# A second x buffer, other orders of the work, weights folded after the first keys, and reciprocals as a power on GpSimd

## The edit

`SCHEDULE` and the orders within a step of TensorE, ScalarE and VectorE are new. A second buffer `xres` holds the x group for the projection; `xT` is loaded again after key and value, `xres` after the projection. The weights are folded between the first keys and round 0 (`prepare_weights`), from buffers of their own instead of `kx[2]`; GpSimd zeroes `kx[2]`. The reciprocal of the first sums moves from VectorE to GpSimd as a power with the exponent minus one, ahead of the distances.

```diff
 
 PARTS = 3
 SCHEDULE = {
-    1: [('acc', 0, -1, 0), ('acc', 0, -1, 1), ('acc', 0, -1, 2), ('ff2', 0, -1, 0)],
-    3: [('attT', 1, -1, 0), ('var', 0, -1, 2)],
-    5: [('proj', 1, -1, 0)],
-    6: [('value', 0, 0, 0)],
-    7: [('key', 1, 0, 0)],
-    8: [('value', 1, 0, 0), ('var', 1, -1, 1)],
-    9: [('attT', 2, -2, 0)],
-    10: [('proj', 2, -2, 0)],
-    11: [('var', 2, -2, 1)],
-    14: [('value', 2, -1, 0)],
-    15: [('ff1', 2, -2, 0)],
-    16: [('key', 2, -1, 0), ('ff1', 2, -2, 1)],
-    17: [('ff1', 2, -2, 2)],
-    18: [('acc', 2, -2, 0)],
-    19: [('acc', 2, -2, 1)],
-    20: [('ff1', 2, -2, 3)],
-    21: [('acc', 2, -2, 2)],
-    22: [('ff2', 2, -2, 0)],
-    24: [('attT', 0, 0, 0)],
-    25: [('var', 2, -2, 2)],
-    27: [('proj', 0, 0, 0)],
-    28: [('var', 0, 0, 1)],
-    30: [('key', 0, 1, 0)],
-    32: [('ff1', 0, 0, 0), ('ff1', 0, 0, 1)],
-    34: [('ff1', 0, 0, 2), ('ff1', 0, 0, 3)],
+    0: [('acc', 0, -1, 0)],
+    1: [('acc', 0, -1, 1)],
+    2: [('attT', 1, -1, 0)],
+    3: [('acc', 0, -1, 2)],
+    4: [('value', 0, 0, 0)],
+    6: [('ff2', 0, -1, 0)],
+    7: [('var', 0, -1, 2), ('key', 1, 0, 0)],
+    10: [('proj', 1, -1, 0), ('value', 1, 0, 0), ('var', 1, -1, 1), ('attT', 2, -2, 0)],
+    12: [('proj', 2, -2, 0)],
+    13: [('var', 2, -2, 1)],
+    15: [('value', 2, -1, 0), ('key', 2, -1, 0)],
+    16: [('ff1', 2, -2, 0), ('ff1', 2, -2, 1)],
+    17: [('ff1', 2, -2, 2), ('acc', 2, -2, 0), ('acc', 2, -2, 1)],
+    21: [('ff1', 2, -2, 3)],
+    22: [('acc', 2, -2, 2)],
+    23: [('ff2', 2, -2, 0)],
+    25: [('var', 2, -2, 2), ('key', 0, 1, 0)],
+    27: [('attT', 0, 0, 0)],
+    28: [('proj', 0, 0, 0)],
+    29: [('var', 0, 0, 1)],
+    32: [('ff1', 0, 0, 0), ('ff1', 0, 0, 1), ('ff1', 0, 0, 2), ('ff1', 0, 0, 3)],
 }
 NORMED = ("proj", "ff2")
 ORDER = [job for part in sorted(SCHEDULE) for job in SCHEDULE[part]]
...
     return layer, d - (layer == 2), r % TB
 
 
-def rounds(eng, step):
+def rounds(eng, step, rest=None):
+
 
     for i in range(FIRST_ROUND, LOOP_FROM):
+        if i == 0 and rest:
+            rest()
         for r in range(STEPS):
             step(i, r)
     with eng.Fori(LOOP_FROM, LOOP_TO) as i:
...
         small = sb("small", [P, 4])
 
         xT = sb("xT", [P, 2, TOK])
+        xres = sb("xres", [P, 2, TOK])
         x1T = sb("x1T", [P, TOK])
         xfT = sb("xfT", [P, TOK])
         yT = sb("yT", [P, TOK])
...
             sp.dma_start(ge[:], gumbel.rearrange("l h s c -> (l h) s c")).then_inc(loaded, 16)
             sp.dma_start(al[:], alphas.rearrange("l h s c -> (l h) s c")).then_inc(loaded, 16)
             sp.dma_start(xT[:, 0], x_groups[0][0]).then_inc(x_loaded[0], 16)
-            sp.dma_start(oWn[:], oW).then_inc(weights_loaded, 16)
-            sp.dma_start(w2n[:], w2).then_inc(weights_loaded, 16)
-            sp.dma_start(cols[:], vectors).then_inc(weights_loaded, 16)
-            for dst, a in ((kWT, kW), (vWT, vW), (w1T, w1), (b1c, b1)):
+            sp.dma_start(kWT[:], kW).then_inc(keys_loaded, 16)
+            sp.dma_start(cols[:], vectors).then_inc(keys_loaded, 16)
+            sp.dma_start(gam[:, 0, :], gammas.rearrange("l h a b -> (l h a b)").partition_broadcast(P)).then_inc(gammas_loaded, 16)
+            for dst, a in ((vWT, vW), (w1n, w1), (oWn, oW), (w2n, w2), (b1c, b1)):
                 sp.dma_start(dst[:], a).then_inc(weights_loaded, 16)
-            sp.dma_start(gam[:, 0, :], gammas.rearrange("l h a b -> (l h a b)").partition_broadcast(P)).then_inc(gammas_loaded, 16)
 
             def step(i, r):
                 for part in range(PARTS * r, PARTS * r + PARTS):
                     for _, kind, layer, c, _ in jobs_in(part, 1):
+                        if kind == "value" and layer < 2 and exists(i, c) and exists(i, c + 1):
+
+                            sp.wait_ge(ready["key"], job_count(i, "key", layer, c))
+                            sp.wait_ge(ready["value"], job_count(i, "value", layer, c))
+                            sp.dma_start(xT[:, layer], x_groups[layer][i + (c + 1)]).then_inc(x_loaded[layer], 16)
                         if kind == "proj" and layer < 2 and exists(i, c) and exists(i, c + 1):
 
                             sp.wait_ge(ready["proj"], job_count(i, "proj", layer, c))
-                            sp.dma_start(xT[:, layer], x_groups[layer][i + (c + 1)]).then_inc(x_loaded[layer], 16)
+                            sp.dma_start(xres[:, layer], x_groups[layer][i + (c + 1)]).then_inc(xres_loaded[layer], 16)
                         if kind == "key" and exists(i, c):
 
                             sp.wait_ge(done["key"], job_count(i, "key", layer, c))
-                            if first(i, c):
+                            if first(i, c) and layer < 2:
                                 sp.wait_ge(layer_zeroed, layer + 1)
+                            if first(i, c) and layer == 2:
+                                sp.wait_ge(last_zeroed, 1)
                             for h in range(H):
                                 rows = slice(h * DK, (h + 1) * DK)
                                 sp.dma_start(kx[layer][rows, h, :], kh[rows, layer, :]).then_inc(kx_filled[layer], 16)
...
-            pe.wait_ge(setup_pool, CENTRE_DONE)
-            pe.wait_ge(weights_loaded, WEIGHT_LOADS * 16)
-            centred_transposes(psJ[2], [oWn[:, l, :] for l in range(L)])
...
-                centred_transposes(psJ[n], [w2n[:, n, c * P:(c + 1) * P] for c in range(FC)])
...
-            pe.wait_ge(wT_done, WT_DONE)
+            def prepare_weights():
+                pe.wait_ge(setup_pool, CENTRE_DONE)
+                pe.wait_ge(keys_loaded, 32)
+                pe.wait_ge(weights_loaded, WEIGHT_LOADS * 16)
+                pe.wait_ge(done["key"], 1)
+                centred_transposes(psJ[2], [oWn[:, l, :] for l in range(L)])
+                for n in range(2):
+                    centred_transposes(psJ[n], [w2n[:, n, c * P:(c + 1) * P] for c in range(FC)])
...
+                           [(w1n[:, n, k * P:(k + 1) * P], slice(at + k, at + k + 1), cols[:, B1, l:l + 1]) for k in range(FC)])
+                nc.tensor.matmul(psT[:, TOK - 1:TOK], identf[:], cols[:, HKB, 0:1], start=True, stop=True).then_inc(wT_ready, 1)
+                pe.wait_ge(wT_done, WT_DONE)
+                pe.wait_ge(folded, FOLDS)
...
                         pe.wait_ge(scaled, norm_no(i, 1, c, 1) + 1)
                         src = x1T[:]
                     else:
+                        if layer == 0 and first(i, c):
+                            pe.wait_ge(keys_loaded, 32)
                         pe.wait_ge(x_loaded[layer], line(i, 16, 16 * (c + 1)))
                         src = xT[:, layer]
-                    nc.tensor.matmul(dst[:], kWT[:, layer], src, start=True, stop=True).then_inc(ready[kind], 1)
+                    nc.tensor.matmul(dst[:], kWg[:] if layer == 2 else kWT[:, layer], src, start=True, stop=True).then_inc(ready[kind], 1)
                 elif kind == "value":
                     if layer == 2:
                         pe.wait_ge(scaled, norm_no(i, 0, c, 2) + 1)
...
                     transposes(dst, [att[:, layer, t, :] for t in range(TB)], ready[kind])
                 elif kind == "proj":
 
-                    nc.tensor.matmul(dst[:], centre_g[:, 1] if layer == 2 else centre[:], x1T[:] if layer == 2 else xT[:, layer],
+                    if layer < 2:
+                        pe.wait_ge(xres_loaded[layer], line(i, 16, 16 * (c + 1)))
+                    nc.tensor.matmul(dst[:], centre_g[:, 1] if layer == 2 else centre[:], x1T[:] if layer == 2 else xres[:, layer],
                                      start=True, stop=False)
                     pe.wait_ge(done["attT"], count("attT"))
                     if layer == 2:
...
 
             def step(i, r):
                 jobs(i, PARTS * r)
+                stage(i, r, 1, causal)
                 stage(i, r, 3, logitsT)
                 jobs(i, PARTS * r + 1)
-                stage(i, r, 1, causal)
                 stage(i, r, -1, scores)
+                stage(i, r, 3, weighted)
                 jobs(i, PARTS * r + 2)
-                stage(i, r, 3, weighted)
-
-            rounds(pe, step)
+
+            rounds(pe, step, prepare_weights)
 
 
         @block.scalar
...
             act.wait_ge(setup_dve, MASK_ROWS)
             nc.scalar.dma_start(bass.AP(skew.tensor, 0, [[S * (SKEW + 1), L * H], [SKEW + 1, S], [1, SKEW]]),
                                 hidden[:].unsqueeze(1).to_broadcast([L * H, S, SKEW])).then_inc(skew_written, 16)
+            act.wait_ge(keys_loaded, 32)
+            nc.scalar.mul(hkb[:, 0:2], cols[:, HKB, 0:2], 0.5).then_inc(setup_act, 1)
             act.wait_ge(gammas_loaded, 16)
             nc.scalar.activation(gam[:, 1, :], gam[:, 0, :], ACT.Abs).then_inc(setup_act, 1)
-            act.wait_ge(setup_act, 2)
+            act.wait_ge(setup_act, 3)
             nc.scalar.activation(gam[:, 2, :], gam[:, 1, :], ACT.Exp, scale=-1.0).then_inc(setup_act, 1)
```

(138 more changed lines are left out.)

## What the kernel has to compute

```python
def attention(q, k, v, src_mask, dam, zero_pad, gammas):
    scores = jnp.einsum('bhqd,bhkd->bhqk', q, k) / math.sqrt(dk)
    sc = jax.nn.softmax(jnp.where(dam[None], scores, NEG), axis=-1)
    sc = sc * smb.astype(sc.dtype) * damb.astype(sc.dtype)
    distcum = jnp.cumsum(sc, axis=-1)
    disttot = jnp.sum(sc, axis=-1, keepdims=True)
    dist = jnp.sqrt(jnp.clip((disttot - distcum) * pos[None, None], 0.0, None))
    te = jnp.clip(jnp.exp(dist * -jax.nn.softplus(gammas)[None]), 1e-05, 100000.0)
    scores = scores * te
    ...
    scores = jax.nn.softmax(scores, axis=-1)
    ...
    return jnp.einsum('bhqk,bhkd->bhqd', scores, v)

def transformer_layer(bmask, query, key, values, apply_pos, p):
    ...
    x = layernorm(query + att @ p['oW'].T + p['ob'], p['ln1_g'], p['ln1_b'])
    if apply_pos:
        ff = jax.nn.relu(x @ p['w1'].T + p['b1']) @ p['w2'].T + p['b2']
        x = layernorm(x + ff, p['ln2_g'], p['ln2_b'])
    return x

y = transformer_layer(1, ctx_1024, ctx_1024, ctx_1024, True, P(0))
x = transformer_layer(1, x, x, x, False, P(1))
x = transformer_layer(0, x, x, y, True, P(2))
```

## Baseline

| what | before |
| --- | --- |
| time, median of 3 executions (us) | 1237.03 (1236.67 to 1237.08) |
| the profiled execution's own time (us) | 1237.03 |
| its span in the trace (us) | 1235.3 |
| TensorE matmuls, busy (us, share of the span) | 1085.4 (88%) |
| VectorE busy | 1004.8 (81%) |
| ScalarE busy | 936.7 (76%) |
| GpSimd busy | 762.7 (62%) |
| granted TensorE clock, mean | 0.96 |
| chain that ended last: TensorE, VectorE, "issue", ScalarE | 56%, 20%, 12%, 6% |
| from 600 to 1140 us: TensorE, VectorE, ScalarE, GpSimd busy (us of 540) | 500.09, 472.52, 444.02, 359.23 |

### Its profile

How to read it: one execution, slowest core, us unless ns; L and a number is a source line. 1 busy time by engine, 2 the same in 40 slices (tenths; PEclk the granted TensorE clock), 3 DMA queues, 4 the chain that set the end, 5 groups by cost and what they waited for, 6 DMA issues and landing times.

```text
span 1235.3 us, 21633 instructions
## 1 busy us (share of the span) xinstructions
PE 1085.4 (88%) x6654; PEld 524.9 (42%) x6654; DVE 1004.8 (81%) x1849; ACT 936.7 (76%) x1653; POOL 762.7 (62%) x609
## 2 busy tenths in 40 slices
PE   3677799999999999999999989999999999998856
PEld 3243344444444444444444444444444444444422
DVE  5666979888897988889897988889798888989360
ACT  2465788787978888787888878798888888787642
POOL 4363866667575766766576666757576676757250
PEclk8679999999999999999999999999999999999966
DMA  5000010100010000000000010001000001000000
GB/s 125 16 13 22 20 24 10 34 17 25 20 31 17 25 21 14 25 26 25 17 27 24 9 34 17 25 19 32 17 25 22 12 26 27 26 18 18 5 13 9
DMA packets 25109, 28.87 MB, mean 23 GB/s; under 512 B 10564, under 2 KB 12532, under 8 KB 25076
## 3 DMA queue, kind: packets, MB, share of 16 engines
q1 hardware_dynamic: 20424, 26.89, 8.0%
q10 hardware_dynamic: 4652, 1.57, 0.7%
HBM read 10.87 MB, written 4.98 MB: 13 GB/s over the span
## 4 chain that ended last, share of the span: by engine, by line
PE 56%; DVE 20%; issue 12%; ACT 6%; DMA 2%; SPq 2%; POOL 1%; DVEq 0%; POOLq 0%; ACTq 0%
PE psS L442 10%; PE psJ L521 9%; PE psJ L512 9%; PE psO L468 5%; DVE W L776 4%; PE psT L397 4%; DVE E L751 4%; DVE W L759 3%; PE psS L439 3%; DVE neg L744 3%; PE psJ L493 2%; PE psJ L519 2%; PE psJ L485 2%; PE psJ L501 2%; DVE neg L780 2%
## 5 line engine op out<-in xcount | busy, mean ns | idle before, releaser
L924 POOL TENSOR_TENSOR W<-W,rden 128x512 f32<-128x512 f32 x192 | 201.4, 1049 | 255.5 <-DVE rden L769 255.3
L917 POOL TENSOR_TENSOR W<-W,decay 128x512 f32<-128x512 f32 x192 | 244.3, 1272 | 161.0 <-DVE W L759 161.0
L928 POOL TENSOR_TENSOR W<-W,neg 128x512 f32<-128x512 f32 x192 | 316.1, 1646 | 11.4 <-DVE neg L780 11.4
L759 DVE TENSOR_TENSOR_SCAN W<-E,keep 128x512 f32<-128x512 f32 x192 | 267.3, 1392 | 8.3 <-ACT E L593 7.9
L442 PE MATMUL psS<-kx,kh 128*64 128x512 f32 x768 | 213.6, 635 | 0.0
L744 DVE TENSOR_REDUCE neg<-psS 128x8 f32<-128x512 f32 x192 | 129.0, 672 | 96.6 <-PE psS L442 96.5
L593 ACT ACTIVATE E<-E 128x512 f32<-128x512 f32 x192 | 120.2, 626 | 66.0 <-DVE E L751 65.6
L468 PEld LDWEIGHTS psO<-vx,PT 128*64 128x64 f32 x3072 | 116.1, 141 | 126.3 <-issue 109.5
L598 ACT ACTIVATE W<-W,small 128x512 f32<-128x512 f32 x192 | 138.0, 719 | 35.0 <-POOL W L924 34.9
L776 DVE SCALAR_TENSOR_TENSOR W<-W,psS 128x512 f32<-128x512 f32 x192 | 129.5, 674 | 13.3 <-ACT W L609 13.3
L512 PE MATMUL psJ<-xfT,w1T 128*128 128x512 f32 x256 | 132.8, 623 | 3.7 <-DVE xfT L820 3.7
(11 more groups left out here) (102 smaller groups left out, 1396.0 us busy)
## 6 DMA issues: line engine op xcount, KB each, us to landing
kx<-kh SPq DMA_DIRECT2D x384, 32.0 KB, 1.9
xT<-in_ctx SPq DMA_DIRECT2D x16, 256.0 KB, 2.6
xT<-in_x SPq DMA_DIRECT2D x16, 256.0 KB, 2.7
out<-outT SPq DMA_DIRECT2D x16, 256.0 KB, 2.0
skew<-hidden ACTq DMA_DIRECT2D x1, 768.0 KB
hT<-skew ACTq DMA_DIRECT2D x2, 384.0 KB, 5.5
kx<-in_L_xattn_w SPq DMA_DIRECT2D x1, 512.0 KB, 4.1
w1T<-in_L_xattn_w SPq DMA_DIRECT2D x1, 512.0 KB, 5.8
```

Of the source, the lines that this page charges most:

```text
L759: nc.vector.tensor_tensor_scan(W[t][:, ::-1], E[t][:, 1:H * S + 1][:, ::-1], keep[:, BMASK[layer]][:, ::-1], 0.0, ALU.add, ALU.mult).then_ ...
L917: nc.gpsimd.tensor_tensor(W[t][:], W[t][:], decay[:, layer], ALU.mult).then_inc(decay_done, 1)
L924: nc.gpsimd.tensor_tensor(per_head(W[t][:]), per_head(W[t][:]), over_keys(rden1[:, t]), ALU.mult).then_inc(dist_done, 1)
L928: nc.gpsimd.tensor_tensor(per_head(W[t][:]), per_head(W[t][:]), over_keys(neg2[:, t]), ALU.add).then_inc(shift2_done, 1)
```

## Timing with the edit

The edit cost 2.0% of the run time.

| what | before | after |
| --- | --- | --- |
| time, median (us) | 1236.85 (4 runs beside it) | 1260.7 (1258.81 to 1262.36, 4 runs) |
| ratio to before, 95% interval | | 1.0197 (1.0174 to 1.0221) |
| span of the profiled execution (us) | 1235.3 | 1260.4 |
| TensorE, VectorE busy (us) | 1085.4, 1004.8 | 1076.3, 977.0 |
| ScalarE, GpSimd busy (us) | 936.7, 762.7 | 935.8, 1087.8 |

The account below looks back on a forecast made before the run. The prediction took TensorE to bound the kernel, with VectorE close behind. From 1237 us it took 21 (x buffer), 5 (reciprocal off VectorE) and 2 (start), giving 1209 us, between 1188 and 1236.

Parts of the forecast that it names:

- has room for a small power: GpSimd: three instructions take 3.97 of a tile's 5.9 us, so it can take the reciprocal as a power.
- The rival with a slow power: GpSimd: a 2 us power makes 5.97 us a tile, 1256 us in all; slower by over 0.2% had chance 0.10.
- the term: VectorE: the reciprocal leaves, 23 us of its chain; with a fifth of the chain of waits, some 5 us come back.
- The second x buffer: TensorE mid-run: key matmuls no longer wait 32 us for the next x group; 21 us counted as gain.
- two thirds: Share of TensorE's 32 us of x waits kept as gain, 21 us, since other waits take some of the place.
- The start: First scores some 9 us earlier, but TensorE's folding, about 10 us, precedes the second tile and holds the first exponential; 2 us left.

## Afterwards

### Why the prediction was wrong

The kernel was forecast at 1209 us, faster by 2.3%, and became slower, 1260.7 us in place of 1236.85. The main cause is the reciprocal of the first sums as a power with exponent minus one on GpSimd: 1646 ns for 128x8 elements, once for each tile. With the reciprocal put back on VectorE and all else as changed the kernel takes 1195.56 us, ratio to before 0.9648 (0.9608 to 0.9688). So the power turns a gain of 3.5% into a loss of 2.0%, 65 us.

**The step that failed: GpSimd "has room for a small power".** The room was counted as a tile's 5.9 us less the 3.97 us of GpSimd's three instructions, and the power was taken as small, with no row that showed its length. That it has only 8 elements per partition says little, as the lengths show: a product in the same place with the same operands takes 204 ns, a power on 4 elements per partition 1017 ns and on 8 elements 1646 ns.

The length alone doesn't refute the step: 3.97 and 1.65 us are 5.62 us, still less than 5.9. Two more faults lie in it. The room was measured against the tile of the old kernel, while the rest of the change brings a tile to 5.62 us (a round of 12 tiles takes 67.42 us with the reciprocal on VectorE). In the changed kernel GpSimd's four instructions take 1.65, 1.43, 1.34 and 1.27 us, 5.68 us together: over that tile before any wait. With its waits a tile comes to 5.98 us ((1123.3 - 191.2) / 13 / 12 from the starts of one job per round), and from 160 to 1140 us GpSimd is busy for 94%.

And idle time in the mean is not room at the place. In the kernel before with the power alone, in the old orders, GpSimd's four instructions add up to 5.59 us, less than the old tile (a round of 70.43 us over 12, 5.87 us). Yet a tile takes 6.11 us there ((1078.1 - 198.9) / 12 / 12), and the time rises by 54 us, to 1292.44 us.

The rival with a slow power, held unlikely, came close with 1256 us, in part by luck. It had 5.97 us a tile from a power of 2 us and unchanged other instructions; measured are 5.98 us from a power of 1.65 us, longer distances (1.34 in place of 1.05 us), a shorter shift and waits.

**Not the place in the order.** With a product of 204 ns in the place of the power (the division left out) the kernel takes 1170.57 us, ratio 0.9446 (0.9407 to 0.9485), and TensorE has 59% of the chain that ended last. Handing the sums straight to GpSimd is thus worth 25 us against the reciprocal on VectorE, where 5 us were counted for taking it off VectorE: the term had the right sign and was too small. The product is no reciprocal, so these 25 us are what a power of 0.2 us would bring, and not a kernel to be had.

**The second x buffer: right about the wait, wrong about its worth.** The forecast took 21 us from the 32 us in which TensorE's key matmuls waited for x. Those waits are indeed gone. But with the buffer alone, in the old orders, the kernel is slower: 1253.72 us, ratio 1.0155 (1.0118 to 1.0191). TensorE's idle time from 160 to 1140 us hardly falls, from 980 - 910.0 = 70 to 980 - 915.7 = 64 us. The waits move (27.7 us for the attention output, 14.2 us before), and the granted clock falls to its lower level in 14 stretches in place of 3, in most of them just where VectorE waits for TensorE. There the same matmul takes 1061 in place of 594 ns, and the longer time counts as busy. So a wait that a trace names is not time that comes back when it is removed; two thirds was a guess, and in the old orders it came out with the wrong sign. Why the kernel loses is read from the trace and was not tested; what the buffer is worth in the new orders was not measured.

**The new orders were left out of the sum.** Buffer, orders and folding together, without the power, bring 43 us (1238.36 beside it to 1195.56), where 23 us were forecast. Since the buffer alone loses 16 us, the gain comes from the orders (which it makes possible: the next group's key now comes ahead of the projection) with the folding. How much each of them does was not taken apart. The waits for x are gone and the clock stays up: from 160 to 1140 us it falls in one stretch, before in 3; what that adds to the gain was not tested.

**The start: right about the order, and its gain not found.** The first scores come 8.5 us earlier (26.3 in place of 34.8 us), where 9 us were expected, and then comes TensorE's folding, 28.8 to 39.0 us, ahead of the second tile. The first exponential comes at 39.53 us, before the change at 38.82 us. So the 2 us that were left in the sum aren't seen at this point.

### What to carry to other kernels

Before work is moved to an engine that "has room", find a row with the length of that very operation on that engine; a small tile doesn't make an operation short. Set the engine's sum per tile against the tile time that the rest of the change is to reach, not against the old one. And when a wait on a load is removed, look at which wait comes next on that engine: in a pipeline that is bound on several engines the idle time may only move.

### What the runs showed of the hardware

A power on GpSimd has a high price per element: 1017 ns for 128x4 and 1646 ns for 128x8, while a product takes 201 and 204 ns for the same sizes. A line through the two gives 388 ns and 157 ns for each element of a partition, an estimate from two sizes.

GpSimd's product for the distances and VectorE's scan slow each other. Two places in the timeline of the kernel after, first GpSimd's, then VectorE's (start us, length us, engine, line, operation):

```profile
627.21 1.04 POOL L957 TENSOR_TENSOR W<-W,rden 128x512 f32<-128x512 f32 x1
...
633.15 1.56 POOL L957 TENSOR_TENSOR W<-W,rden 128x512 f32<-128x512 f32 x1
```

```profile
627.68 1.65 DVE L790 TENSOR_TENSOR_SCAN W<-E,keep 128x512 f32<-128x512 f32 x1 [0.34 <-ACT E L622]
...
632.66 1.21 DVE L790 TENSOR_TENSOR_SCAN W<-E,keep 128x512 f32<-128x512 f32 x1
```

Where the product starts first it takes 1.04 us and the scan 1.65 us; where the scan starts first it takes 1.21 us and the product 1.56 us. All such pairs of the kernel after, from 160 to 1140 us, go the same way: the 93 products that start during a scan take 1.44 to 2.05 us and the scan 1.21 to 1.23; where the product starts first and the two overlap, 40 times, it takes 1.04 us and the scan 1.60 to 2.06; the 35 products that meet no scan take 1.04 us. So the one that starts later is lengthened. The Trainium skill says in "GPSIMD Engine Reference", section "Specifications", that GpSimd shares its interfaces to SBUF with VectorE, with contention where an instruction of VectorE has two inputs in SBUF; the scan has two (`E` and `keep`), and the trace agrees.

With the reciprocal on VectorE the product for the distances has a median of 1042 ns over the run, and with a product of 204 ns in the power's place a mean of 1044 ns. In the changed kernel its mean is 1342 ns: the longer power also moved it into the scan's time.
